# Sums of two groups of edges in one 36-wide strip, loads per four groups, and a weighing split in two

## The chip, the cores and the metric

One core of one Trainium2 chip runs the whole kernel. The metric is the device time of one execution in microseconds, the median of three runs.

## What is computed

One layer of a message-passing network on a graph: 6250 nodes of 160 numbers (64 scalars and 32 vectors of 3), 206250 edges sorted by their destination. The reference, cut to its core:

```python
x0 = node_input[:, :MUL0]                      # node_input = relu(layernorm(x))
x1 = node_input[:, MUL0:].reshape(N, MUL1, 3)
h = jax.nn.relu(edge_length_embedded @ W_fc1 * (1.0 / np.sqrt(N_BASIS))) * RELU_GAIN
w = h @ W_fc2 * (1.0 / np.sqrt(N_RADIAL))
w0, w1, w2, w3 = (w[:, :64], w[:, 64:128], w[:, 128:160], w[:, 160:192])
si0, si1 = _fctp_scalar_attr(x0, x1, a, W_si0, W_si1)
l0, l1 = _fctp_scalar_attr(x0, x1, a, W_l1_0, W_l1_1)
y0 = l0[edge_src]
y1 = l1[edge_src]
m0 = w0 * y0 * e0
m1 = (w1 * y0)[:, :, None] * e1[:, None, :]
m2 = (w2 * e0)[:, :, None] * y1
m3 = w3 * jnp.einsum('eud,ed->eu', y1, e1) * INV_SQRT3
s0 = jax.ops.segment_sum(m0, edge_dst, num_segments=N) * inv   # s1, s2, s3 likewise
...
return jnp.concatenate([out0, out1.reshape(N, 3 * MUL1)], axis=1)
```

The result is x plus this layer. `e0` and `e1` are the four attributes of an edge, `edge_length_embedded` its ten radial numbers.

## The kernel before

Everything is float32. The kernel has two stages. The node stage normalises the 6250 rows of x, multiplies them with the weights of `l0` and `l1`, and stores the rows of 160 numbers in a `table` in device memory; x itself stays in SBUF. The edge stage then goes through the edges in *groups* of 4 tiles of 128 edges (T = 4), 403 groups in all, four groups to a *turn* (G = 4), two turns to a *pair*; the loops of all engines run over pairs or turns. Five engines work on it, each with its own hand-written order, tied by semaphores:

- GpSimd gathers the rows of `table` by source node, one indirect DMA for each tile (128 rows of 640 bytes), four for each group, into `y[:, j]`, one of four buffers (`gather_group`, L381). It waits for the indices (`ld_idx`) once per two groups, and ahead of every group for the messages that used the same buffer four groups ago (`msg_done`).
- SyncE issues the loads from device memory (`load_half`): per two groups the radial rows (10 partitions x 1024, L239), the indices (L244) and the attributes (L248). It waits for TensorE, for gathers and for messages before a buffer is loaded again. Every eight groups it stores a block of the output.
- TensorE has a first layer `fc1` for group g (L887), the second layer `fc2` for group g-1 (L894), and `windows` for group g-2 (L922, L924).
- ScalarE does the relu between the two layers (L487).
- VectorE does the rest (`messages`): `which` compares each edge's destination with a strip of W = 32 nodes, a 0/1 tile (`hot[..., 0, :]`, L680); then it waits for the gather; `edge_dots` multiplies y1 and e1 (L656), `weigh` multiplies the 0/1 tile with the four attributes (L686, a row of 4 x 128 elements per partition), `sum_dots` sums (L661), and three products make the messages `msg` (L667, L672, L677).

`windows` sums the messages of a group by destination: `msg` is the stationary operand, the weighted strip `hot` the moving one, 128 columns for one part and 64 for the other, into a bank of PSUM of its own for each group (`ps_s[:, s]`, two in turn). Edges are sorted, so the 512 edges of a group reach only a short strip of nodes. `accumulate` (L742) adds the bank into `acc`, which holds the sums of all nodes in SBUF, at the strip's first node, in four additions (64 x 32, 64 x 96, 96 x 32 and 32 x 32 elements). It comes after the messages of the next group; the first node of the strip is read into a register by `base_of` (L745), once for each group. Two kinds of wait bind VectorE and TensorE: `accumulate` waits for `win_done`, and `windows` waits for `msg_done` and, for the bank, for `acc_done`.

Once in a pair of turns one block of 128 nodes is finished: ScalarE copies its sums, TensorE applies the last weights (`last_linear`, within `windows` of place j = 7), VectorE adds x (`finish`, L727).

Before the edge stage VectorE computes how far every destination lies from its group's first, and a flag: where a distance is 32 or more, or edges aren't in order, a slower general path is run. The first destinations are spread by a matmul with 404 columns (L869).

## Time and profile before

| | us |
|---|---|
| median of 3 runs | 2120.7 |
| the three runs | 2112.1 to 2124.83 |
| profiled execution, its time | 2121.36 |
| its span (first to last instruction) | 2119.6 |
| busy: TensorE | 2011.7 |
| busy: TensorE's weight loads | 1594.9 |
| busy: VectorE | 1681.0 |
| busy: GpSimd | 1571.5 |
| busy: ScalarE | 342.6 |

The mean granted clock of TensorE in that execution is 0.933 of full speed. PE stands for TensorE's matmuls, PEld for its weight loads, DVE for VectorE, ACT for ScalarE, POOL for GpSimd, SP for SyncE; an ending q means the queue (the engine's sequencer) rather than the unit. Lines L... are lines of the kernel. Busy time says how long an engine was at work, not whether anything waited for it; matmuls are pipelined, and the ends of their records are modelled. An interval between two starts is therefore a better measure than a duration. "Idle before" with a releaser says how long an engine stood still and what ended that; "issue" is idle time for which the profile shows no releaser. GpSimd's busy time in the edge stage is that of writing a gather's descriptors, not that of the transfer.

### The profile page before, as it was taken

The page shows a single profiled execution, that of the slowest core. Times are in us where ns is not written, and L with a number is a line of the kernel's source. Part 1 is how long each engine was busy: PE and PEld are TensorE (multiplying, and loading weights), DVE is VectorE, ACT ScalarE, POOL GpSimd, SP SyncE. Part 2 cuts the span into 40 slices and gives each one's busy share as a digit, 9 for nine tenths or more (in the row PEclk, how much of TensorE's full clock was granted, in tenths as well). Part 3 has the DMA queues.
Part 4 walks back from the last instruction along what each step waited for, and adds up shares of the span by engine and source line. Part 5 has one row for each costly group of instructions (what it writes and reads, how often), then busy time and mean ns, then how long its engine had stood idle before and what let it go on. Part 6 is the DMA issues. An engine that isn't in the chain of part 4 may idle for free.

```text
span 2119.6 us, 41982 instructions
## 1 busy us (share of the span) xinstructions
PE 2011.7 (95%) x11466; PEld 1594.9 (75%) x11466; DVE 1681.0 (79%) x4639; ACT 342.6 (16%) x636; POOL 1571.5 (74%) x1637
## 2 busy tenths in 40 slices
PE   6999999999999999999999999999999999999998
PEld 6776777787777777777778777877777777777777
DVE  5488888878888788878788878888788888888886
ACT  5211111111111111111111111111111111111111
POOL 6477777777777777777777777777777777777775
PEclk8699999989999899989998999999899999999998
DMA  5222222222222222222222222222222222222222
GB/s 149 71 72 71 73 73 73 73 74 74 73 74 73 72 74 73 74 73 74 73 74 72 73 75 73 72 73 75 73 72 75 73 73 74 73 72 74 72 74 57
DMA packets 160622, 158.30 MB, mean 75 GB/s; under 512 B 87570, under 2 KB 132534, under 8 KB 160602
## 3 DMA queue, kind: packets, MB, share of 16 engines
q0 software_dynamic: 77376, 132.16, 23.2%
q1 hardware_dynamic: 82088, 24.49, 5.0%
q10 hardware_dynamic: 1138, 1.43, 0.2%
q8 instruction: 8, 0.13, 0.0%
q14 instruction: 12, 0.10, 0.0%
HBM read 149.90 MB, written 8.03 MB: 75 GB/s over the span
## 4 chain that ended last, share of the span: by engine, by line
POOL 28%; issue 23%; DMA 21%; DVE 18%; PE 9%; POOLq 1%; DVEq 1%; ACT 0%; ACTq 0%; SPq 0%
POOL y L381 28%; DMA y<-table,idx 20%; DVE hot L686 6%; DVE msg L667 6%; DVE dot L661 4%; PE ps_s L922 2%; PE ps_w L894 2%; PE ps_s L924 1%; PE ps_h L887 1%; DVE dots L656 1%; PE ps_w L855 1%; DVE acc L742 0%; POOLq L390 0%; PE ps_h L844 0%; DVEq L745 0%
## 5 line engine op out<-in xcount | busy, mean ns | idle before, releaser
L381 POOL DMA_INDIRECT y<-table,idx x1612 | 1537.5, 954 | 525.2 <-issue 471.0
L894 PEld LDWEIGHTS ps_w<-w_fc,hr 100*128 100x128 f32 x3224 | 538.1, 197 | 331.1 <-issue 331.1
L894 PE MATMUL ps_w<-w_fc,hr 100*128 100x192 f32 x3224 | 661.7, 350 | 0.0
L922 PE MATMUL ps_s<-hot,msg 128*128 128x128 f32 x3216 | 480.8, 296 | 65.8 <-DVE msg L677 63.6
L922 PEld LDWEIGHTS ps_s<-hot,msg 128*128 128x128 f32 x3216 | 433.2, 205 | 109.6 <-DVE msg L677 104.9
L487 ACT ACTIVATE hr<-ps_h 100x512 f32<-100x512 f32 x403 | 240.6, 597 | 1671.7 <-PE ps_h L887 1671.7
L887 PE MATMUL ps_h<-rad,w_fc 10*100 10x512 f32 x806 | 462.8, 655 | 1.4 <-issue 1.4
L656 DVE TENSOR_TENSOR dots<-y,attr_sb 128x384 f32<-128x384 f32 x404 | 226.3, 560 | 267.2 <-DMA y<-table,idx 267.1
L924 PE MATMUL ps_s<-hot,msg 128*128 128x64 f32 x3216 | 427.4, 279 | 0.0
L924 PEld LDWEIGHTS ps_s<-hot,msg 128*128 128x128 f32 x3216 | 418.3, 203 | 0.0
L742 DVE TENSOR_TENSOR acc<-acc,ps_s 64x32 f32 (+1 forms) x1612 | 326.2, 202 | 72.6 <-PE ps_s L924 32.3
L667 DVE TENSOR_TENSOR msg<-ps_w,y 128x512 f32<-128x512 f32 x404 | 278.8, 690 | 22.2 <-PE ps_w L894 9.7
L686 DVE TENSOR_TENSOR hot<-hot,attr_sb 128x512 f32<-128x512 f32 x403 | 275.3, 683 | 0.0
L661 DVE TENSOR_REDUCE dot<-dots 128x128 f32<-128x384 f32 x404 | 235.6, 583 | 0.0
L672 DVE TENSOR_TENSOR msg<-ps_w,y 128x384 f32<-128x384 f32 x404 | 220.5, 546 | 0.0
L680 DVE TENSOR_TENSOR hot<-iota_w,dst_rel 128x128 f32<-128x128 f32 x403 | 117.7, 292 | 14.4 <-issue 1.6
L887 PEld LDWEIGHTS ps_h<-rad,w_fc 10*100 10x100 f32 x806 | 102.8, 165 | 31.0 <-issue 2.9
L677 DVE TENSOR_TENSOR msg<-ps_w,dot 128x128 f32<-128x128 f32 x404 | 112.9, 279 | 0.0
L446 ACT ACTIVATE hid<-xres,shift,rstd 128x160 f32 (+1 forms) x98 | 47.8, 509 | 0.5 <-DVE shift L567 0.5
L906 PE MATMUL ps_s<-w_out,fin_in 128*128 128x160 f32 x94 | 25.4, 354 | 14.2 <-DVE msg L677 14.2
L844 PE MATMUL ps_h<-ident,hid 128*128 128x128 f32 x49 | 18.3, 382 | 20.3 <-ACT hid L446 20.2
L727 DVE SCALAR_TENSOR_TENSOR xres<-ps_s,a_sb,xres 128x160 f32 x47 | 17.8, 378 | 22.0 <-PE ps_s L924 22.0
(83 smaller groups left out, 510.8 us busy)
## 6 DMA issues: line engine op xcount, KB each, us to landing
y<-table,idx POOLq DMA_INDIRECT x1612, 2.5
rad<-in_radial SPq DMA_DIRECT2D x202, 40.0 KB
xres<-in_x SPq DMA_DIRECT2D x7, 560.0 KB, 4.9
out<-xres SPq DMA_DIRECT2D x49, 80.0 KB
table<-y SPq DMA_DIRECT2D x6, 560.0 KB, 3.2
idx<-in_src SPq DMA_DIRECT2D x202, 4.0 KB
attr_sb<-in_attr SPq DMA_DIRECT2D x202, 16.0 KB
dst_i<-in_dst ACTq DMA_DIRECT2D x1, 808.0 KB, 7.2
```

Source lines behind the costliest of these rows:

```text
L381: nc.gpsimd.indirect_dma_start(out=y[:, j, t, :], out_offset=None, in_=table, in_offset=bass.IndirectOffsetOnAxis(ap=idx[:, j // HALF, col ...
L487: nc.scalar.activation(hr[:, s, :], ps_h[0:N_RADIAL, s, 0:GE], ACT.Relu, scale=K_RADIAL).then_inc(relu_done, 1)
L656: nc.vector.tensor_tensor(dots[:, lo:hi, :, :], vectors(j, lo, hi), attr_of(j, 1, 4, lo, hi).unsqueeze(3).to_broadcast([P, hi - lo, 3, MUL1]),
L661: nc.vector.tensor_reduce(dot[:, lo:hi, :], dots[:, lo:hi, :, :].rearrange("p t d u -> p t u d"), AX.X, ALU.add).then_inc(dot_done, 1)
L667: nc.vector.tensor_tensor(msg[:, s, lo:hi, 0:2 * MUL0].rearrange("p t (k u) -> p t k u", k=2), ps_w[:, s, lo:hi, 0:2 * MUL0].rearrange("p ...
L672: nc.vector.tensor_tensor(msg[:, s, lo:hi, 2 * MUL0:M - MUL1].rearrange("p t (d u) -> p t d u", d=3), ps_w[:, s, lo:hi, 2 * MUL0:NW - MUL1 ...
L686: nc.vector.tensor_tensor(hot[:, s, :, 1:V, :], hot[:, s, :, 0:1, :].to_broadcast([P, T, 4, W]), attr_of(j, 0, 4).unsqueeze(3).to_broadcas ...
L742: nc.vector.tensor_tensor(to, to, p[rows, cols].rearrange("p (v n) -> p v n", n=W), ALU.add).then_inc(acc_done, 1)
L887: nc.tensor.matmul(ps_h[0:N_RADIAL, j % 2, 0:GE], w_fc1[:, :], rad[:, j // HALF, (j % HALF) * GE:(j % HALF + 1) * GE], start=True, stop=Tr ...
L894: ins = nc.tensor.matmul(ps_w[:, s, t, 0:NW], hr[:, s, t * P:(t + 1) * P], w_fc2[:, :], start=True, stop=True)
L922: nc.tensor.matmul(ps_s[:, s, 0:4 * W], msg[:, s, t, 0:P], hot[:, s, t, 1:V, :], start=(t == 0), stop=(t == T - 1))
L924: ins = nc.tensor.matmul(ps_s[:, s, 4 * W:6 * W], msg[:, s, t, P:M], hot[:, s, t, 0:2, :], start=(t == 0), stop=(t == T - 1))
```

## The change

Three things are changed.

1. Sums of two groups (a *span*, 1024 edges) go into one bank of PSUM, over a strip of W = 36 nodes instead of 32, counted from the first destination of the span. `windows` starts a bank at an even group and goes on in it at the odd one; its products with 144 and 72 columns now alternate tile by tile, where four of 128 stood before four of 64. `accumulate` runs once for two groups, after the messages of the next even group. `which` of an even group waits for `windows` of the group two before, since `accumulate` no longer does that for it. The first nodes of the strips are loaded into registers four at a time, once for eight groups. The matmul that spreads them has 202 columns.
2. Indices and attributes of an edge come as five numbers in one array `edges`, loaded once per turn of four groups (128 partitions x 80 numbers), double-buffered by turns. The radial rows of a turn come in one load as four bands of ten partitions at 0, 32, 64 and 96 (106 partitions x 512); `w_fc1` is loaded four times to match. A gather takes its index from the array with five numbers for each edge. GpSimd waits for `ld_edge` once per turn and for `msg_done` once per two groups, for a count that is one group further on than the first of the two needs.
3. `weigh` is split: tiles 0 and 1 before the wait for the gather, tiles 2 and 3 after `edge_dots`.

The arithmetic per edge is the same. `last_linear` moves from the place j = 7 to j = 6.

The diff, cut to what is spoken of here:

```diff
-W = 32
+W = 36
...
+SPAN = 2
+SPANS = GROUPS // SPAN
...
+ROW = 32
...
-            def load_half(i, c, first):
-                k = i * 2 + c
+            def load_turn(i, c, first):
                 if not first:
-                    sp.wait_ge(fc1_done, (k - 1) * HALF)
+                    sp.wait_ge(fc1_done, (i - 1) * G)
                     sp.sem_inc(sp_passed, 1)
-                sp.dma_start(rad[:, c, :], radial[:, bass.ds(k * HALF * GE, HALF * GE)]).then_inc(ld_rad[c], 16)
+                sp.dma_start(rad[:, c, :], radial_rows[:, bass.ds(i * GE, GE)]).then_inc(ld_rad[c], 16)
                 if not first:
-                    for j in range(HALF * c, HALF * c + HALF):
-                        sp.wait_ge(gathered[j], i * (16 * T))
+                    sp.wait_ge(msg_done, (i - 1) * G * 4)
                     sp.sem_inc(sp_passed, 1)
-                sp.dma_start(idx[:, c, :], src[:, bass.ds(k * HALF * T, HALF * T)]).then_inc(ld_idx[c], 16)
-                if not first:
-                    sp.wait_ge(msg_done, (k - 1) * HALF * 4)
-                    sp.sem_inc(sp_passed, 1)
-                sp.dma_start(attr_sb[:, c, :, :], attr[:, bass.ds(k * HALF * T, HALF * T), :]).then_inc(ld_attr[c], 16)
-
-            for c in range(2):
-                load_half(0, c, True)
+                sp.dma_start(edge[:, c, :, :], edges[:, bass.ds(i * G * T, G * T), :]).then_inc(ld_edge[c], 16)
+
+            for i in range(2):
+                load_turn(i, i, True)
...
-            def gather_group(i, j, first, landed):
-                if j % HALF == 0:
-                    pool.wait_ge(ld_idx[j // HALF], i * 16 + 16)
-                if not first:
-                    pool.wait_ge(msg_done, (i * G + j - G + 1) * 4)
+            def gather_group(turn, c, j, first, landed):
+                i = turn * 2 + c
+                if j == 0:
+                    pool.wait_ge(ld_edge[c], turn * 16 + 16)
+                if not first and j % HALF == 0:
+                    pool.wait_ge(msg_done, (i * G + j - G + HALF) * 4)
                     pool.sem_inc(pool_passed, 1)
                 for t in range(T):
-                    col = (j % HALF) * T + t
                     nc.gpsimd.indirect_dma_start(
                         out=y[:, j, t, :], out_offset=None, in_=table,
-                        in_offset=bass.IndirectOffsetOnAxis(ap=idx[:, j // HALF, col:col + 1], axis=0),
+                        in_offset=bass.IndirectOffsetOnAxis(ap=edge[:, c, j * T + t, 0:1], axis=0),
                     ).then_inc(landed[t], 16)
...
-            act.dma_start(w_fc1[:, :], wf1).then_inc(ld_w, 16)
...
+            for j in range(G):
+                act.dma_start(w_fc1[j * ROW:j * ROW + N_BASIS, :], wf1).then_inc(ld_w, 16)
...
-                return attr_sb[:, j // HALF, (j % HALF) * T + lo:(j % HALF) * T + hi, a:b]
+                return edge[:, j // G, j % G * T + lo:j % G * T + hi, 1 + a:1 + b].bitcast(F32)
...
-            def weigh(g, j, s):
+            def weigh(j, s, lo, hi):
+                return nc.vector.tensor_tensor(hot[:, s, lo:hi, 1:V, :], hot[:, s, lo:hi, 0:1, :].to_broadcast([P, hi - lo, 4, W]),
+                                               attr_of(j, 0, 4, lo, hi).unsqueeze(3).to_broadcast([P, hi - lo, 4, W]), ALU.mult)
+
+            def messages(k, j, first):
+                g, s = k * (2 * G) + j, j % 2
+                i = k * 2 + j // G
+                if j % G == 0:
+                    dve.wait_ge(ld_edge[j // G], k * 16 + 16)
+                if j % SPAN == 0 and not first:
+                    dve.wait_ge(win_done, g - 1)
+                which(g, s)
                 dve.wait_ge(hot_done, g + 1)
-                nc.vector.tensor_tensor(hot[:, s, :, 1:V, :], hot[:, s, :, 0:1, :].to_broadcast([P, T, 4, W]),
-                                        attr_of(j, 0, 4).unsqueeze(3).to_broadcast([P, T, 4, W]), ALU.mult).then_inc(msg_done, 1)
-
-            def messages(i, j):
-                g, s = i * G + j, j % 2
-                if j % HALF == 0:
-                    dve.wait_ge(ld_attr[j // HALF], i * 16 + 16)
-                which(g, s)
-                dve.wait_ge(gathered[j], i * (16 * T) + 16 * T)
+                weigh(j, s, 0, T // 2)
+                dve.wait_ge(gathered[j % G], i * (16 * T) + 16 * T)
                 edge_dots(j)
-                weigh(g, j, s)
+                weigh(j, s, T // 2, T).then_inc(msg_done, 1)
                 dve.wait_ge(dots_done, g + 1)
...
-            def accumulate(g, s, base, first, block=None):
-
-                dve.wait_ge(win_done, g + 1)
+            def accumulate(span, s, base, first, block=None, done=None):
+
+                done = span * SPAN + SPAN if done is None else done
+
+                dve.wait_ge(win_done, done)
                 if block is not None:
                     finish(block, ps_s[:, s, FIN:FIN + C])
                 if not first:
-                    dve.wait_ge(acc_done, g * 4)
+                    dve.wait_ge(acc_done, span * 4)
...
-            def base_of(g):
-                return dve.value_load(base_i[0:1, bass.ds(g, 1)], min_val=0, max_val=N - 1)
+            def bases_of(at, n):
+                _, bases = nc.values_load_multi_w_load_instructions(
+                    base_i[0:1, bass.ds(at, n)], engines=[dve.engine], min_val=0, max_val=N - 1,
+                    skip_runtime_bounds_check_because="dst names rows of x, as in the reference's own sums")
+                return bases
 
             def windowed():
                 def pair(k, first, last_of_block):
+                    begin = 0 if first else 1
+                    bases = bases_of(k * G - begin, G - 1 + begin)
                     for j in range(2 * G):
-                        g = k * (2 * G) + j
-                        messages(k * 2 + j // G, j % G)
-                        if j >= 1 or not first:
-                            accumulate(g - 1, (j - 1) % 2, base_of(g - 1), first and j == 1,
+                        messages(k, j, first and j < 2)
+                        if j % SPAN == 0 and (j or not first):
+                            span, s = k * G + j // SPAN - 1, (j // SPAN - 1) % 2
+                            accumulate(span, s, bases[j // SPAN - 1 + begin], first and j == SPAN,
                                        k - LAG if last_of_block and j == 6 else None)
...
-            def fc1(i, j):
-
-                if j % HALF == 0:
-                    pe.wait_ge(ld_rad[j // HALF], i * 16 + 16)
-                nc.tensor.matmul(ps_h[0:N_RADIAL, j % 2, 0:GE], w_fc1[:, :], rad[:, j // HALF, (j % HALF) * GE:(j % HALF + 1) * GE],
-                                 start=True, stop=True).then_inc(fc1_done, 1)
+            def fc1(k, j):
+
+                c, at = j // G, slice(j % G * ROW, j % G * ROW + N_BASIS)
+                if j % G == 0:
+                    pe.wait_ge(ld_rad[c], k * 16 + 16)
+                nc.tensor.matmul(ps_h[0:N_RADIAL, j % 2, 0:GE], w_fc1[at, :], rad[at, c, :], start=True, stop=True).then_inc(fc1_done, 1)
...
-            def windows(g, s, first, block=None):
-
+            def windows(k, j, first, block=None):
+
+                g, s, bank = k * (2 * G) + j, j % 2, j // SPAN % 2
+                begins, ends = j % SPAN == 0, j % SPAN == SPAN - 1
                 pe.wait_ge(msg_done, g * 4 + 4)
-                if not first:
-                    pe.wait_ge(acc_done, (g - 1) * 4)
+                if begins and not first:
+                    pe.wait_ge(acc_done, (k * G + j // SPAN - 1) * 4)
                 if block is not None:
-                    last_linear(block, 0, ps_s[:, s, FIN:FIN + C])
+                    last_linear(block, 0, ps_s[:, bank, FIN:FIN + C])
                 for t in range(T):
-                    nc.tensor.matmul(ps_s[:, s, 0:4 * W], msg[:, s, t, 0:P], hot[:, s, t, 1:V, :], start=(t == 0), stop=(t == T - 1))
-                for t in range(T):
-                    ins = nc.tensor.matmul(ps_s[:, s, 4 * W:6 * W], msg[:, s, t, P:M], hot[:, s, t, 0:2, :], start=(t == 0), stop=(t == T - 1))
+                    nc.tensor.matmul(ps_s[:, bank, 0:4 * W], msg[:, s, t, 0:P], hot[:, s, t, 1:V, :],
+                                     start=(begins and t == 0), stop=(ends and t == T - 1), skip_group_check=True)
+                    ins = nc.tensor.matmul(ps_s[:, bank, 4 * W:6 * W], msg[:, s, t, P:M], hot[:, s, t, 0:2, :],
+                                           start=False, stop=(ends and t == T - 1), skip_group_check=True)
                 ins.then_inc(win_done, 1)
...
-                        if j >= 2 or not first:
-                            windows(g - 2, j % 2, first and j < 4, k - LAG if finish and j == 7 else None)
+                        if j >= 2:
+                            windows(k, j - 2, first and j < 6, k - LAG if finish and j == 6 else None)
+                        elif not first:
+                            windows(k - 1, 2 * G - 2 + j, False)
...
+    radial_rows = np.zeros(((G - 1) * ROW + N_BASIS, EP // G), np.float32)
+    for j in range(G):
+        radial_rows[j * ROW:j * ROW + N_BASIS] = radial.reshape(N_BASIS, -1, G, GE)[:, :, j].reshape(N_BASIS, -1)
+    numbers = np.concatenate([get["src"].astype(np.int32)[:, None], get["edge_attr_4"].astype(np.float32).view(np.int32)], axis=1)
...
-        "src": by_tile(get["src"], 0),
+        "edges": by_tile(numbers, 0),
```

On GpSimd, in the loop over the edge stage, this stands for two groups before. Each DMA row is one gather, `x3` three more of its kind; the ISA rows set a register.

```order
L377 ISA [waits ld_idx0]
L381 DMA y<-table,idx 128x160 [waits msg_done]
L381 DMA y<-table,idx 128x160 x3
L377 ISA
L381 DMA y<-table,idx 128x160 [waits msg_done]
L381 DMA y<-table,idx 128x160 x3
```

And this, for four groups, now:

```order
L367 ISA [waits ld_edge0]
L370 DMA y<-table,edge 128x160 [waits msg_done]
L370 DMA y<-table,edge 128x160 x7
L367 REGISTER_ALU
L370 DMA y<-table,edge 128x160 [waits msg_done]
L370 DMA y<-table,edge 128x160 x7
```

Four gathers behind one wait have become eight; nothing else moved on this engine.

On VectorE, in the same loop, this stands between the messages of one group (its comparison L680 first) and the next before; `acc` are the sums, `base_i` the strip's first node:

```order
L680 TENSOR_TENSOR hot<-iota_w,dst_rel 128x4x32
L656 TENSOR_TENSOR dots<-y,attr_sb 128x384 [waits gathered1]
L686 TENSOR_TENSOR hot<-hot,attr_sb 128x4x128 [waits hot_done]
L661 TENSOR_REDUCE dot<-dots 128x128 [waits dots_done]
...
L745 TENSOR_LOAD base_i
...
L742 ISA [waits acc_done,win_done]
L742 TENSOR_TENSOR acc<-acc,ps_s 64x32
...
L742 TENSOR_TENSOR acc<-acc,ps_s 64x3x32
...
L742 TENSOR_TENSOR acc<-acc,ps_s 96x32
...
L742 TENSOR_TENSOR acc<-acc,ps_s 32x32
```

And this now, for an odd group, which no `accumulate` follows, up to the comparison of the next even group:

```order
L672 TENSOR_TENSOR hot<-iota_w,dst_rel 128x4x36
L688 REGISTER_ALU
L677 TENSOR_TENSOR hot<-hot,edge 128x2x144 [waits hot_done]
L648 TENSOR_TENSOR dots<-y,edge 128x384 [waits gathered1]
L677 TENSOR_TENSOR hot<-hot,edge 128x2x144
L653 TENSOR_REDUCE dot<-dots 128x128 [waits dots_done]
L659 TENSOR_TENSOR msg<-ps_w,y 128x4x128 [waits fc2_done]
L664 TENSOR_TENSOR msg<-ps_w,y 128x4x96
L669 TENSOR_TENSOR msg<-ps_w,dot 128x4x32 [waits dot_done]
L672 ISA [waits win_done]
L672 TENSOR_TENSOR hot<-iota_w,dst_rel 128x4x36
```

The four additions and the load of the base went out from behind the odd group, one weighing became two, the first of them ahead of the wait for the gather, and a wait for `win_done` now stands ahead of the comparison of the even group.

## Rows read from the trace of the kernel before

**Rows 1.** The page: its first part (busy time by engine) and the head of its fourth, the chain that ended last.

```profile
PE 2011.7 (95%) x11466; PEld 1594.9 (75%) x11466; DVE 1681.0 (79%) x4639; ACT 342.6 (16%) x636; POOL 1571.5 (74%) x1637
...
POOL 28%; issue 23%; DMA 21%; DVE 18%; PE 9%; POOLq 1%; DVEq 1%; ACT 0%; ACTq 0%; SPq 0%
```

**Rows 2.** GpSimd: the gathers' group (busy, mean ns, idle before), and a row of its waits.

```profile
L381 POOL DMA_INDIRECT y<-table,idx x1612 | 1537.5, 954 | 525.2 <-issue 471.0 <-DVE msg L667 52.1 <-DVE hot L686 2.1
...
POOL y L381 <- DVE msg L667: 52.1, 171, 0.3
```

**Rows 3.** Timeline of GpSimd, first gathers and the last (start, duration, idle before).

```profile
75.27 1.17 POOL L381 DMA_INDIRECT y<-table,idx  x1 [34.57 <-issue]
76.75 0.95 POOL L381 DMA_INDIRECT y<-table,idx  x1 [0.30 <-issue]
...
96.75 0.95 POOL L381 DMA_INDIRECT y<-table,idx  x1 [0.30 <-issue]
...
2102.44 0.94 POOL L381 DMA_INDIRECT y<-table,idx  x1 [0.30 <-issue]
```

**Rows 4.** Timeline, two long gathers, and SyncE's load of indices before the second.

```profile
1034.95 1.28 POOL L381 DMA_INDIRECT y<-table,idx  x1 [0.30 <-issue]
...
1044.22 0.33 SPq L244 DMA_DIRECT2D idx<-in_src  x1
...
1045.28 1.21 POOL L381 DMA_INDIRECT y<-table,idx  x1 [0.30 <-issue]
```

**Rows 5.** Timeline, the last product of group 71 and the first gather of group 74.

```profile
446.42 0.28 DVE L677 TENSOR_TENSOR msg<-ps_w,dot 128x128 f32<-128x128 f32 x1
...
448.43 1.30 POOL L381 DMA_INDIRECT y<-table,idx  x1 [0.30 <-issue]
```

**Rows 6.** Timeline of VectorE: its first product, and a group that waits for nothing.

```profile
81.79 0.56 DVE L656 TENSOR_TENSOR dots<-y,attr_sb 128x384 f32<-128x384 f32 x1 [8.60 <-DMA y<-table,idx]
...
1044.31 0.29 DVE L680 TENSOR_TENSOR hot<-iota_w,dst_rel 128x128 f32<-128x128 f32 x1
...
1044.98 0.68 DVE L686 TENSOR_TENSOR hot<-hot,attr_sb 128x512 f32<-128x512 f32 x1
...
1047.47 0.90 DVE L742 TENSOR_TENSOR acc<-acc,ps_s 64x32 f32 x4
1048.41 0.29 DVE L680 TENSOR_TENSOR hot<-iota_w,dst_rel 128x128 f32<-128x128 f32 x1
```

**Rows 7.** Timeline of TensorE: a group at the half clock, one at the full.

```profile
1021.88 2.08 PE L922 MATMUL ps_s<-hot,msg 128*128 128x128 f32 x8 [0.53 <-DVE msg L677]
...
1030.16 1.91 PE L922 MATMUL ps_s<-hot,msg 128*128 128x128 f32 x8
...
1045.24 1.05 PE L922 MATMUL ps_s<-hot,msg 128*128 128x128 f32 x8
1046.13 1.00 PE L924 MATMUL ps_s<-hot,msg 128*128 128x64 f32 x8
...
1049.49 1.06 PE L922 MATMUL ps_s<-hot,msg 128*128 128x128 f32 x8
```

**Rows 8.** DMA issues: count, size of one, and median time to landing where known.

```profile
rad<-in_radial SPq DMA_DIRECT2D x202, 40.0 KB
xres<-in_x SPq DMA_DIRECT2D x7, 560.0 KB, 4.9
...
idx<-in_src SPq DMA_DIRECT2D x202, 4.0 KB
attr_sb<-in_attr SPq DMA_DIRECT2D x202, 16.0 KB
```

**Rows 9.** Timeline of the head: ScalarE's load, its first deviation, and the bases' matmul.

```profile
4.28 0.64 ACTq L433 DMA_DIRECT2D w_fc<-in_w_fc  x1
...
7.84 0.30 ACT L441 ACTIVATE std<-mean_var,eps 128x7 f32<-128x7 f32 x1 [1.07 <-DVE mean_var L558]
...
13.36 1.71 PE L869 MATMUL ps_w<-base_f,ones 1*128 1x404 f32 x2
```

122 lines of the change are left out of this document (61 added, 61 removed).

## The prediction

> **What bounds the kernel now.** I read the page first (share of each engine, then the chain that ended last), then the costliest groups, then who waited for whom on GpSimd, then the timelines, since busy shares alone mislead here. The page has TensorE busy for 95% of the span, which looks like the bound, yet the chain gives TensorE 9% and puts most of its time on GpSimd, "issue" and the gathers' transfers [rows 1]. The group of the gathers says why: 1612 indirect DMAs of 954 ns each are 1537.5 us, and the idle time ahead of them is 525.2 us, of which 34.57 is the wait before the first [rows 2, 3]. The reader is to see that the rest is no waiting: (525.2 - 34.6) / 1611 = 0.305 us for each, and where the list of waits names VectorE as the releaser, 171 times, the longest is still 0.3 us [rows 2]. So every gather starts 0.3 us after the one before, whoever was behind it. The timeline agrees: 16 steps from 76.75 to 96.75 are 1.25 us each [rows 3]. TensorE's busy share is high because its records overlap and because it runs slowly part of the time, not because anything waits for it.
>
> The span is thus three terms: 75.3 us before the first gather, 2102.44 - 75.27 = 2027.2 us to the start of the last, 17.2 us after it, in all 2119.6. The profiled execution took 2121.4 us, 1.8 more than its span, and lies 0.7 above the median of 2120.7, whose three runs go from 2112.1 to 2124.8. Of the 2027.2, 1611 x 1.25 = 2013.8 are the plain steps. The other 13.4 us are some 43 gathers that take 1.0 to 1.5 us, such as those at 1034.95 (1.28) and 1045.28 (1.21) [rows 3, 4].
>
> **Part by part.** *Gathers.* Their number, shape and form stay. The order shows eight in a row behind one wait where four stood; the register instruction between them goes once per group to once per two. Since the gap is 0.30 us within a group and across groups alike [rows 2, 3], this gives 0. The wait itself becomes one group stricter: ahead of an even group g the messages of g-3 must be done, not only those of g-4. Behind that waiting instruction stand eight gathers, and every engine's work behind them. Here the worst place of the trace: the messages of group 71 end at 446.42 + 0.28 = 446.70, and group 74's first gather starts at 448.43 [rows 5]. There 1.73 us are left; so this costs 0 as long as VectorE falls no further behind. Without that cover it costs the lag over 1.73.
>
> *VectorE.* A group without waiting takes 1048.41 - 1044.31 = 4.10 us, of which the four additions are 1048.41 - 1047.47 = 0.94 and weighing 0.61 [rows 6]. Additions once per two groups save 0.47. Weighing goes from 512 to 2 x 288 elements in a row: 12.5% of 0.61 is 0.08, plus one more instruction's start, between nothing and the 0.2 us that a small operation steps by in the additions (0.94 / 4 = 0.23); I take 0.06. Width 36 adds about 0.02 each to the comparison and the additions. In sum 4.10 - 0.47 + 0.14 + 0.03 = 3.80 us against a gather period of 5.03 (2027.2 / 403). The base loads move from every group to four in a row per eight; the trace hides them behind running operations, and doubled they would still fit in the 1.2 us of idle time. The comparison of an even group gets a wait for the windows of g-2; the additions of g-2 waited for just these in the same place before, so it is no later, and behind it stands only VectorE's own work on g. None of the saving reaches the end, since VectorE is not what the gathers wait for.
>
> *TensorE.* At the full clock a group takes 1049.49 - 1045.24 = 4.25 us, at the half clock 1030.16 - 1021.88 = 8.28 [rows 7]. The four products with 128 columns take 1.05 us [rows 7]; 144 columns add an eighth, 0.13 at most, 0.26 at the half clock. Those with 64 columns grow to 72; the bound is again an eighth, but I take 0, since eight of them take 1.00 us, as long as eight wider ones, and so don't hang on columns [rows 7]. Putting them alternately is what the last group does already. The four rows of partitions for the first layer (106 of them) change neither columns nor count. So 4.4 against 5.03 us: still not the bound, but what is left between stretches at the half clock shrinks from 0.78 to 0.65 a group.
>
> *Loads.* SP issues per four groups two DMAs instead of six. Each load is now two turns deep. The one for turn 19 waits for the messages of group 71, ended at 446.70; its first gather (group 76) starts 10.1 us after 448.43, so 11.8 us are left in the worst place, and the 560 KB of x land in 4.9 us [rows 5, 8]. It is hidden. What may change is the 13.4 us of long gathers. The long one at 1045.28 starts 1.06 us after SP's load of indices at 1044.22 [rows 4], and about half of the 43 start 0.9 to 1.1 us behind such a load. The issues fall from 3 x 202 + 49 to 2 x 101 + 49, so by their number 13.4 becomes 5.1. The bounds are 0 (all stalls go) and, by bytes, 28: 202 x 60 KB = 12.1 MB become 101 x (212 + 40) KB = 25.5 MB [rows 8]. I take the number, since the stalls follow the 4 KB load and not the larger ones.
>
> *Head and tail.* The broadcast of bases has 202 columns instead of 404, 0.8 us of the row of 1.71; three more small loads are issued by ScalarE ahead of its table load, at up to 0.64 each, of which 1.07 is covered by its wait for the statistics: +0.3 to +0.9 [rows 9]. Together 0, within 1 us. After the last gather the products are an eighth wider at the half clock: +0.2.
>
> Sum: 75.3 + 2013.8 + 5.1 + 17.4 + 1.8 = 2113.4; I say 2114.
>
> **Two rules that speak against it.** The gather at 76.75 took 0.95 us with VectorE idle until 81.79, and so did those with VectorE at work; busy or idle makes no difference to it [rows 3, 6]. The Trainium skill (SBUF — State Buffer, Who interferes with whom) has a VectorE instruction with two SBUF inputs contend with a GpSimd instruction that reads SBUF; by that rule two weighings instead of one would lengthen gathers. The trace doesn't show it.
> Neighbouring indices lay 4 bytes apart, now 20. The Trainium skill (GPSIMD Engine Reference, Performance pitfalls for Q7 kernels) says that reading SBUF with a step of more than 8 bytes costs half as much again per element. One gather takes one index of each partition, so the step should not be walked; no row can show it before the change. As a mechanism of this kernel it is a rival below.
>
> **Rivals.**
> *A: the long gathers stay or grow with the bytes.* The larger rows speak for it, the small load ahead of the one at 1045.28 against it. Time 2121 (as now) to 2136 (28 us of stalls).
> *B, slower: the stricter wait bites.* Place: GpSimd's wait ahead of an even group. It decides from a lag over 1.73 us more than now. One more group at the half clock adds 8.28 - 5.03 = 3.25, so 1.5 us are waited each time. The mean granted clock of 0.933 means 284 us at the half clock, at most 26 stretches of 11 us: 39 us, 2153. For it: wider products, less room to catch up. Against: VectorE is 0.3 us a group quicker, and one stretch as it is now does not reach.
> *C, slower: gathers by indices 20 bytes apart take longer.* Each 13 ns is 21 us, 1%; were all like the long one at 1034.95, 1612 x 0.33 = 532 us, 2646 [rows 4]. Against it: columns 0 to 3 of the indices start at different offsets now, and their gathers all take 0.94 or 0.95. By the page's half as much again, put on the whole 0.95 of a gather, an estimate would be 766 us more.
> *D, faster: the step of 1.25 us shrinks by 13 ns or more with fewer waits or less on VectorE.* Time 2093. Against: 0.30 us everywhere [rows 2].
> *E: the strip is too narrow and the other path runs.* In the reference's edges the largest distance in 1024 edges is 34, under 35.5; then the time would be several times as long. Next to nothing.
>
> **How the numbers follow.** Forecast 0.73 (own range 2108 to 2121), A 0.17, B 0.05, C 0.02, D 0.03. Predicted 2114. A measurement of this kernel tells 1% (21 us) from no change; faster by more means under 2099.5, which only D and a rest of the forecast give: 0.04. Slower means over 2141.9, B and half of C: 0.06. Within 1%: 0.90. Range: the forecast's 2108 less 6 for the spread of the runs, 2102; above, A to its middle and the spread, 2131.
>
> **What would show it.** Right: gathers still 0.95 with 0.30 between, over 1600 of them; no wait of GpSimd on messages over 0.3 us; the first at 75 us; fewer than 25 gathers over 1.0 us; VectorE busy down by some 100 us and its wait for gathers up; additions 804 instead of 1612. Wrong: a wait on messages of a microsecond or more (B), a plain gather over 0.96 us (C) or under 0.94 (D), or as many long gathers as now (A).

## The result and the profile after

The changed kernel takes 2156.3 us in the median of 8 runs (2149.7 to 2164.2). The kernel before took 2116.8 us in 8 runs beside it. The ratio is 1.0186, with a 95% interval of 1.0161 to 1.0211: 39.6 us slower, where 2114 and a range up to 2131 had been predicted. The profiled execution took 2160.0 us (span 2158.2).

The page of the kernel after, its first part, and the head of the chain that ended last:

```profile
PE 2041.0 (95%) x11466; PEld 1650.0 (76%) x11466; DVE 1604.0 (74%) x4237; ACT 342.4 (16%) x636; POOL 1605.5 (74%) x1637
...
POOL 34%; PE 18%; issue 18%; DVE 12%; DMA 11%; DVEq 2%; POOLq 0%; ACT 0%
```

The chain is still led by GpSimd, as in [rows 1], but TensorE's share of it doubled, from 9% to 18%. The gathers' group, then two rows of GpSimd's waits (total us, times, longest):

```profile
L370 POOL DMA_INDIRECT y<-table,edge x1612 | 1571.8, 975 | 531.0 <-issue 503.7 <-DVE msg L669 27.0 <-DVE hot L677 0.3
...
POOL y L370 <- issue: 503.7, 1541, 32.8
POOL y L370 <- DVE msg L669: 27.0, 70, 4.1
```

Against [rows 2] the mean gather went from 954 to 975 ns. The longest wait on messages is 4.1 us where it had been 0.3. Timeline of GpSimd, the first and last gathers, and between them the longest wait:

```profile
73.07 1.17 POOL L370 DMA_INDIRECT y<-table,edge  x1 [32.80 <-issue]
...
1932.23 0.95 POOL L370 DMA_INDIRECT y<-table,edge  x1 [4.15 <-DVE msg L669]
...
2142.12 0.95 POOL L370 DMA_INDIRECT y<-table,edge  x1 [0.30 <-issue]
```

By the same sum as in the prediction: first gather 73.07 instead of 75.27 (-2.2), from first to last start 2069.05 instead of 2027.17 (+41.9), behind it 16.1 instead of 17.2 (-1.1), together +38.6 of span. The plain step is still 1.25 us. What the steps take beyond 1611 x 1.25, called the step excess below, is 55.3 us instead of 13.4: 34.3 of the difference is longer gathers (1571.8 - 1537.5). Some 7 more are six gaps over the plain 0.3 us: the two longest, 5.7 us together, are put down to messages, the other four to "issue", and all six are gone where the stricter wait is loosened (e8 below). Gathers over 1.0 us are 242 instead of 46. So the loss is the term that the prediction had put at 5.1.

Where it comes from shows in a stretch of the changed kernel's timeline. Columns are start, duration, engine, and in brackets the idle time and what ended it:

```profile
1028.02 0.26 SPq L239 DMA_DIRECT2D rad<-in_radial_rows  x1
1028.26 0.95 POOL L370 DMA_INDIRECT y<-table,edge  x1 [0.30 <-issue]
...
1033.82 0.56 DVE L648 TENSOR_TENSOR dots<-y,edge 128x384 f32<-128x384 f32 x1 [4.48 <-DMA y<-table,edge]
1034.29 0.45 DVE L677 TENSOR_TENSOR hot<-hot,edge 128x288 f32<-128x288 f32 x1
1034.51 1.06 POOL L370 DMA_INDIRECT y<-table,edge  x1 [0.30 <-issue]
```

Two things are to be seen. First, the radial rows are loaded 0.24 us ahead of the group's last gather, and its rows come 5.56 us after that gather's start. Wherever VectorE waited for rows in the kernel before, they came after 2.56 us in the median, beside a load of radial numbers or not. Second, the next gather starts at 1034.51, while weighing runs until 1034.74, and takes 1.06 instead of 0.95.

The second is a rule of the whole trace. I sorted all 1612 gathers by what VectorE was doing at their start, and took the mean of their duration less 0.95 us. The last products (msg<-ps_w, dot) and the few instructions of finished blocks are left out of the table; they lengthen nothing either.

```
VectorE at the gather's start         before: gathers, excess   after: gathers, excess
weighing (hot<-hot, edge)             41, +0.267 us             221, +0.102 us
dots (dots<-y, edge)                  34, +0.072                136, +0.155
comparison (hot<-iota_w, dst_rel)      9, +0.024                123, +0.018
products with PSUM (msg<-ps_w, y)    391, -0.003                326, -0.003
sum of dots (one input)              348, -0.004                181, -0.003
additions, x4 (acc<-acc, ps_s)       374, -0.003                133, -0.003
idle                                 390, -0.003                405, -0.002
```

The three with both inputs in SBUF lengthen a gather, everything else doesn't. Of the 242 long gathers 241 start under one of the three, of the 46 in the kernel before 45; the exception is the first gather of either trace. The excess follows the end of that instruction: a gather is held until 0.13 us before it. This explains the two long gathers of [rows 4] too. At 1045.28 it is the weighing of [rows 6], and ahead of the one at 1034.95 stands this:

```profile
1034.73 0.68 DVE L686 TENSOR_TENSOR hot<-hot,attr_sb 128x512 f32<-128x512 f32 x1
```

The kernel before mostly escapes this by its rhythm. Rows land 2.56 us after the last gather's start, which is two steps of 1.25 and a little. So the dots start just behind a gather's start, dots and weighing end before the next, and nothing with two SBUF inputs lies over one. VectorE found the rows just landed (dots under 2.7 us behind the last gather's start) in 340 of 401 groups before, in 88 after.

### The profile page after: what moved, and what is told of

It is laid out like the page before. It is cut to its first block, busy times and chain, and to the rows that moved or that the text cites. A ratio compares the mean times of both kernels' runs of the same rounds, so it can differ in the third digit from the quotient of the medians.

```text
span 2158.2 us, 36443 instructions
## 1 busy us (share of the span) xinstructions
PE 2041.0 (95%) x11466; PEld 1650.0 (76%) x11466; DVE 1604.0 (74%) x4237; ACT 342.4 (16%) x636; POOL 1605.5 (74%) x1637
## 4 chain that ended last, share of the span: by engine, by line
POOL 34%; PE 18%; issue 18%; DVE 12%; DMA 11%; DVEq 2%; POOLq 0%; ACT 0%
POOL y L370 34%; DMA y<-table,edge 11%; PE ps_s L929 6%; PE ps_w L899 5%; PE ps_h L893 3%; PE ps_s L931 3%; DVE hot L677 3%; DVE dots L648 2%; DVE dot L653 2%; DVE msg L664 1%; DVE acc L740 1%; DVE msg L669 1%; DVE msg L659 1%; DVEq L743 1%; DVE hot L672 1%
## 5 line engine op out<-in xcount | busy, mean ns | idle before, releaser
L370 POOL DMA_INDIRECT y<-table,edge x1612 | 1571.8, 975 | 531.0 <-issue 503.7
L929 PE MATMUL ps_s<-hot,msg 128*128 128x144 f32 x3216 | 784.7, 328 | 86.5 <-DVE acc L740 56.7
L899 PE MATMUL ps_w<-w_fc,hr 100*128 100x192 f32 x3224 | 669.8, 353 | 0.8 <-ACT hr L479 0.8
L929 PEld LDWEIGHTS ps_s<-hot,msg 128*128 128x128 f32 x3216 | 543.7, 207 | 105.4 <-DVE acc L740 63.1
L931 PE MATMUL ps_s<-hot,msg 128*128 128x72 f32 x3216 | 577.8, 264 | 0.0
L931 PEld LDWEIGHTS ps_s<-hot,msg 128*128 128x128 f32 x3216 | 549.1, 206 | 0.0
L648 DVE TENSOR_TENSOR dots<-y,edge 128x384 f32<-128x384 f32 x404 | 225.2, 557 | 264.5 <-DMA y<-table,edge 263.6
L677 DVE TENSOR_TENSOR hot<-hot,edge 128x288 f32<-128x288 f32 x805 | 366.3, 455 | 14.0
L740 DVE TENSOR_TENSOR acc<-acc,ps_s 64x36 f32 (+3 forms) x808 | 169.0, 209 | 88.4 <-PE ps_s L931 68.7
L672 DVE TENSOR_TENSOR hot<-iota_w,dst_rel 128x144 f32<-128x144 f32 x403 | 124.3, 308 | 69.2 <-PE ps_s L931 37.4
L488 ACT ACTIVATE fin_in<-acc 128x512 f32 (+1 forms) x49 | 30.5, 623 | 8.2 <-DVE acc L740 8.2
```

What stands on the lines that cost most here:

```text
L370: nc.gpsimd.indirect_dma_start(out=y[:, j, t, :], out_offset=None, in_=table, in_offset=bass.IndirectOffsetOnAxis(ap=edge[:, c, j * T + t, ...
L648: nc.vector.tensor_tensor(dots[:, lo:hi, :, :], vectors(j % G, lo, hi), attr_of(j, 1, 4, lo, hi).unsqueeze(3).to_broadcast([P, hi - lo, 3, ...
L677: return nc.vector.tensor_tensor(hot[:, s, lo:hi, 1:V, :], hot[:, s, lo:hi, 0:1, :].to_broadcast([P, hi - lo, 4, W]), attr_of(j, 0, 4, lo, ...
L740: nc.vector.tensor_tensor(to, to, p[rows, cols].rearrange("p (v n) -> p v n", n=W), ALU.add).then_inc(acc_done, 1)
L899: ins = nc.tensor.matmul(ps_w[:, s, t, 0:NW], hr[:, s, t * P:(t + 1) * P], w_fc2[:, :], start=True, stop=True)
L929: nc.tensor.matmul(ps_s[:, bank, 0:4 * W], msg[:, s, t, 0:P], hot[:, s, t, 1:V, :], start=(begins and t == 0), stop=(ends and t == T - 1), ...
```

## The experiments

Twelve more kernels were run, each beside runs of the kernel before, which its ratio refers to. "Excess" is the step excess of the profiled execution alone, "long" the gathers over 1.0 us, "late" how often rows that VectorE waited for came over 3.0 us after the last gather's start.

```
kernel                          ratio to before (95%)    excess  long  late
before                          1                         13.4    46     1
changed                         1.0186 (1.0161-1.0211)    55.3   242    86
e1  changed, 112 rows           1.0060 (1.0042-1.0077)    25.5   137    35
e2  changed, weighing whole     1.0305 (1.0250-1.0360)    88.2   242   101
e3  both                        1.0117 (1.0084-1.0151)    37.1   145    49
e4  before + load of 106 rows   1.0437 (1.0401-1.0474)   129.4   299    75
e5  changed, radial as before   1.0053 (1.0031-1.0075)    32.0   128     9
e6  before, weighing on start   1.0801 (1.0762-1.0839)   173.5   641   167
e7  before, weighing between    1.0015 (0.9996-1.0034)    14.2    69     3
e8  changed, looser wait        1.0165 (1.0127-1.0203)    52.5   273    78
e9  before + load of 112 rows   1.0003 (0.9982-1.0023)    19.4    66     4
e10 e3, weighing last           1.0153 (1.0128-1.0177)    36.9    82   100
e11 before, weighing in halves  1.0054 (1.0034-1.0074)    24.0   221     3
e12 e5, halves between starts   0.9971 (0.9954-0.9987)     3.9    23     9
```

The theories on the 1.9%: T1, the load of 106 partitions delays rows and so throws VectorE out of its rhythm; T2, the half of weighing ahead of the wait meets the gathers' starts by itself; T3, the stricter wait and the wider strip.

### The number of rows in a load (e1, e4, e9)

e1 pads the radial rows with six rows of zeros:

```diff
-        rad = sb("rad", [(G - 1) * ROW + N_BASIS, 2, GE])
+        rad = sb("rad", [112, 2, GE])
-    radial_rows = np.zeros(((G - 1) * ROW + N_BASIS, EP // G), np.float32)
+    radial_rows = np.zeros((112, EP // G), np.float32)
```

> The changed kernel, with the radial rows padded from 106 to 112 partitions (six rows of zeros that no product reads); nothing else. Theory T1: a load of 106 partitions is spread over few DMA engines (2 divides 106, 16 does not), holds back the gathers issued beside it (they land 5.5 us after their start instead of 2.55), and so puts VectorE out of step. By T1 the gathers near the load land after about 2.6 us, long gathers (over 1.0 us) fall from 242 to under 80, and the ratio to the kernel before is 1.000 (0.997 to 1.004), some 2112 to 2122 us. Theory T2: the first half of weighing, ahead of the wait, runs over the starts of gathers whatever the loads do; then the ratio stays at 1.015 or above. Theory T3: the stricter wait and the wider strip cost it; also 1.015 or above.

Measured: 1.0060. Two thirds of the loss are gone: far below what T2 and T3 forecast. But T1 had forecast at most 1.004 and under 80 long gathers, and 137 are left. e4 puts such a load of 106 rows into the kernel before, and e9 the same with 112:

```diff
                 sp.dma_start(rad[:, c, :], radial[...]).then_inc(ld_rad[c], 16)
+                if not first and c == 0:
+                    sp.wait_ge(ld_spare, i * 16 - 16)
+                    sp.dma_start(spare_in[:, 0, :], spare_rows[:, bass.ds(i * GE, GE)]).then_inc(ld_spare, 16)
```

> The kernel before with one more load per four groups, of 106 partitions by 512 numbers of a spare array into a tile that nothing reads (work added, no result changed). T1: this load alone brings the loss: gathers issued beside it land after about 5.5 us, long gathers rise from 46 to over 150, ratio 1.010 to 1.020. T2 and T3: the loads are hidden, ratio 1.000 to 1.003.

> The kernel before with the same spare load per four groups as in the run with 106 partitions, but of 112 (224 KB instead of 212; work added, no result changed). T1 (it is the number 106, which leaves the transfer to few of the 16 DMA engines, and not the load or its bytes): rows land after 2.6 to 3 us, ratio 1.000 to 1.010 instead of 1.044. Rival (bytes and one more load of SP do it): 1.035 or above, since it moves 6% more bytes.

Measured: 1.0437 and 1.0003. The load of 106 rows costs 4.4%, over twice what T1 forecast; that of 112 rows, with more bytes, costs nothing. SyncE's queue in e4 and then in e9 (packets, MB, share of 16 DMA engines' time), each with the gathers' group:

```profile
q1 hardware_dynamic: 92888, 46.20, 7.8%
...
L389 POOL DMA_INDIRECT y<-table,idx x1612 | 1616.9, 1003 | 558.7 <-issue 502.0 <-DVE hot L694 23.7 <-DMA idx<-in_src 23.0
```

```profile
q1 hardware_dynamic: 94888, 47.44, 8.7%
...
L389 POOL DMA_INDIRECT y<-table,idx x1612 | 1543.5, 958 | 522.3 <-issue 480.9 <-DVE msg L675 34.4 <-DMA idx<-in_src 2.7
```

The packets tell how a load is spread. The kernel before has 82,088 of them. The 100 added loads make 108 packets each with 106 rows, and 128 with 112. With one packet for each row, 2 are left over in the first and 16 in the second. The Trainium skill (DMA: Bandwidth & Descriptors, Why a DMA increments its semaphore by 16 and not by 1) says that each engine that takes part adds one write of its own for the semaphore, and that a load is spread over the largest number of engines up to 16 that divides its slowest dimension: 2 for 106 and 16 for 112. The counts agree. So do the packets' times. The 106 packets of such a load run from 0.9 to 6.3 us behind its issue (changed kernel, medians), so for 5.4 us, with 1.8 of them under way in the mean; 112 of them run from 1.0 to 2.3 us, with 9.8 under way (e1). The shares of time say the same: (7.8% x 2228.9 - 5.0% x 2119.6) x 16 = 1086 us, 10.9 us for each load of 106 rows, which over two engines is an estimate of 5.4 us each. My reading is that a gather's rows that go through the two busy engines wait behind this; the profile doesn't show it packet by packet, but the landings fit. In groups whose last gather starts from 1.5 us before the load's issue to 3 us behind it, rows that VectorE waited for come after 5.16 us (median, changed kernel), 5.38 (e4), 2.67 (e1) and 2.60 (e9); in the other groups after 2.55 to 2.63 in all four. In e3 and e10, which also have 112 rows, they come after 3.0 us beside a load; why is open.

### Weighing whole again (e2, e3)

```diff
-                weigh(j, s, 0, T // 2)
                 dve.wait_ge(gathered[j % G], i * (16 * T) + 16 * T)
                 edge_dots(j)
-                weigh(j, s, T // 2, T).then_inc(msg_done, 1)
+                weigh(j, s, 0, T).then_inc(msg_done, 1)
```

e3 has the 112 rows as well.

> The changed kernel with weighing as one instruction behind the wait for the gathers again; nothing else. T1: the load of 106 partitions stays, so VectorE still falls out of step: ratio 1.012 to 1.020. T2 (the half of weighing ahead of the wait is what meets the starts of gathers): ratio 1.004 or below, long gathers under 80. T3 (stricter wait, wider strip): 1.015 or above.

> The changed kernel with both: radial rows padded to 112 partitions and weighing as one instruction behind the wait. T1: as the run with 112 rows alone, 0.995 to 1.003. T2: as the run with whole weighing alone. If both causes add, this one alone comes to 1.000 or below. T3: 1.015 or above even here.

Measured: 1.0305 and 1.0117. T2 falls as the cause of the 1.9%: without the early half it is slower, by 1.2% and 0.6%. But T1's own ranges (up to 1.020 for e2, up to 1.003 for e3) were too low as well, so something beside the loads costs time here. The timeline of e3 shows what:

```profile
1031.53 0.75 DVE L678 TENSOR_TENSOR hot<-hot,edge 128x576 f32<-128x576 f32 x1
1032.13 0.97 POOL L371 DMA_INDIRECT y<-table,edge  x1 [0.30 <-issue]
```

With 36 columns weighing takes 0.75 us instead of 0.68 and ends 1.36 us behind a gather's start; with 32 it ended at 1.23 (both from the medians of groups in step). The next start is at 1.25. Here the gather at 1032.13 is 0.02 us longer; over the trace 295 gathers start under weighing and are 0.075 us longer in the mean, 22 us. So the wider strip pushes weighing over a start, and the halves mend that. This much of T3 is right: where weighing is whole, the strip has a price.

### The wait of GpSimd (e8)

```diff
-                if not first and j % HALF == 0:
-                    pool.wait_ge(msg_done, (i * G + j - G + HALF) * 4)
+                if not first:
+                    pool.wait_ge(msg_done, (i * G + j - G + 1) * 4)
```

> The changed kernel with GpSimd's wait ahead of every group again, for the messages of g-4, instead of ahead of every second for g-3. Theory T1: the stricter wait costs only the 7 us that the trace of the changed kernel shows, ratio to the kernel before 1.013 to 1.018. Theory T3 (the stricter wait is the cause): 1.005 or below.

Measured: 1.0165, not to be told from 1.0186. No wait of GpSimd on VectorE is over 0.3 us now, but the excess is still 52.5 us, all of it in longer gathers. The wait's part of T3 falls. What waited before doesn't come back as time: the gathers' busy time is 4.6 us larger instead (1576.4 against 1571.8).

### The radial loads as before (e5)

The two loads of 10 partitions by 1024 numbers return; the load of indices with edge data and all else stay.

```diff
-                sp.dma_start(rad[:, c, :], radial_rows[:, bass.ds(i * GE, GE)]).then_inc(ld_rad[c], 16)
+                sp.dma_start(rad[:, c, :], radial[:, bass.ds(n * HALF * GE, HALF * GE)]).then_inc(ld_rad[c], 16)
```

> The changed kernel with the radial numbers loaded as before (10 partitions by 1024 numbers, twice per four groups); all else as changed. The runs so far leave two parts of the change's loss: with 112 partitions instead of 106 the ratio went from 1.019 to 1.006. Theory T1, sharpened: what is left there comes from the 224 KB in one load, which still holds rows back a little (landing 2.6 to 3.0 us instead of 2.56), so that VectorE's two-input instructions meet starts of gathers; with the load as before rows land after 2.56 us, the step excess is 15 us or less, ratio 0.998 (0.995 to 1.001). Rival: the strip, the halves of weighing and the wait cost the rest; ratio stays at 1.004 or above.

Measured: 1.0053, as with 112 rows. The sharpened T1 is wrong: rows are late only 9 times, yet half a per cent stays. So a second cause is left that has nothing to do with the radial loads.

### One instruction on and off a start (e6, e7)

Both move one line of the kernel before, and add no work. In e6 weighing stands behind the vector products, in e7 behind the dot products.

```diff
                 edge_dots(j)
-                weigh(g, j, s)
...
                 vector_products(j, s)
+                weigh(g, j, s)
                 dve.wait_ge(dot_done, g + 1)
                 dot_products(s)
```

> The kernel before with one line moved: weighing stands behind the vector products instead of ahead of the sum of the dots. No work is added. Against the gathers' starts every 1.25 us it would run from some 2.4 to 3.0 us after the start of the dots, across the start at 2.5. Theory of contention (a gather that starts while VectorE runs an instruction with two SBUF inputs is held until 0.1 us before that one's end): one gather in four is 0.3 to 0.45 us longer, 400 x 0.3 to 0.45 = 120 to 180 us, ratio 1.04 to 1.09. Rival (long gathers come from the loads or from something else): ratio 0.998 to 1.003.

> The kernel before with weighing moved one line further, behind the dot products: from some 2.7 to 3.25 us after the start of the dots, between the gathers' starts at 2.5 and 3.75. Same work and same end of the messages as in the run where it stands on a start. Theory of contention: few gathers are hit, ratio 1.00 to 1.01, below the other run by over 0.03. Rival: both runs alike.

Measured: 1.0801 and 1.0015. Timeline of e6, where weighing lies over a gather's start:

```profile
1005.59 0.55 DVE L672 TENSOR_TENSOR msg<-ps_w,y 128x384 f32<-128x384 f32 x1
1006.05 0.68 DVE L686 TENSOR_TENSOR hot<-hot,attr_sb 128x512 f32<-128x512 f32 x1
1006.21 1.34 POOL L381 DMA_INDIRECT y<-table,idx  x1 [0.30 <-issue]
```

And of e7, where it starts 0.05 and 0.11 us behind one:

```profile
1004.15 0.95 POOL L381 DMA_INDIRECT y<-table,idx  x1 [0.30 <-DVE msg L672]
1004.20 0.68 DVE L686 TENSOR_TENSOR hot<-hot,attr_sb 128x512 f32<-128x512 f32 x1
...
1009.16 0.95 POOL L381 DMA_INDIRECT y<-table,idx  x1 [0.30 <-issue]
1009.27 0.68 DVE L686 TENSOR_TENSOR hot<-hot,attr_sb 128x512 f32<-128x512 f32 x1
```

The same instruction costs the gather 0.39 us or nothing, by whether it starts 0.16 us ahead of it or 0.05 us behind. In e6, 359 gathers start under weighing, 0.384 us longer each: 138 of 173.5 us. This is the cause shown by itself. The Trainium skill (SBUF — State Buffer, Who interferes with whom) has the rule: a VectorE instruction with two SBUF inputs contends with a GpSimd instruction that reads SBUF, and whoever issues second is blocked. These runs agree, with the hold ending 0.13 us before VectorE's record does. The same section tells of a probe in which `tensor_tensor` did not stall a DMA, and infers that writing descriptors is not touched by it; here a `tensor_tensor` holds GpSimd's gathers back, and the measurement decides.

### The halves alone, and where to put weighing (e11, e10, e12)

e11 is the kernel before with weighing in halves as the change has them.

> The kernel before with weighing in halves around the wait, the third part of the change alone. By the offsets in the trace of before the first half leaves the busy stretch behind the dots, so all that follows comes 0.26 us earlier: the comparison from 3.69 to 3.98 us after a start instead of from 3.95 to 4.24, over the start at 3.75. Theory of contention: one gather in four is held by about 0.05 to 0.13 us, ratio 1.005 to 1.025. Rival (moving half of the weighing off the path costs nothing): 0.998 to 1.002.

Measured: 1.0054, so T2 is right in this: the halves by themselves have a price, though a small one. Timeline of e11:

```profile
1034.58 0.29 DVE L680 TENSOR_TENSOR hot<-iota_w,dst_rel 128x128 f32<-128x128 f32 x1
1034.90 0.42 DVE L685 TENSOR_TENSOR hot<-hot,attr_sb 128x256 f32<-128x256 f32 x1
1035.12 1.02 POOL L381 DMA_INDIRECT y<-table,idx  x1 [0.30 <-issue]
...
1040.11 0.29 DVE L680 TENSOR_TENSOR hot<-iota_w,dst_rel 128x128 f32<-128x128 f32 x1
1040.19 1.03 POOL L381 DMA_INDIRECT y<-table,idx  x1 [0.30 <-issue]
```

Half of weighing less in the busy stretch brings the comparison from 3.95 to 3.75 us behind a start, where a gather starts too. 244 gathers begin under it and are held by 0.055 us in the mean. VectorE became earlier, and landed on a start. That e1 and e5 keep about as much (0.6 and 0.5%) doesn't make it the same loss: of the 32.0 us excess of e5, gathers under the comparison are 4.9, under the dots 8.9, and under weighing 12.6.

e10 is e3 with weighing behind the dot products.

> The changed kernel with 112 partitions of radial rows, and weighing as one instruction behind the dot products, in every group. By the offsets read from the runs before (from a start of a gather: weighing of 0.75 us from 2.61 to 3.36, the comparison from 4.3 to 4.6 in even groups and from 3.36 to 3.67 in odd ones) nothing with two SBUF inputs lies over the starts at 2.5, 3.75 or 5.0 while VectorE is in step. Theory (what 112 partitions left, 0.6%, is the comparison and the halves of weighing lying over starts): step excess falls from 25 us to under 16, ratio 0.998 (0.995 to 1.001). Rival (the rest is the strip, the wait or the load): 1.004 or above.

Measured: 1.0153; this expectation was wrong. Timeline of e10:

```profile
1075.72 0.75 DVE L678 TENSOR_TENSOR hot<-hot,edge 128x576 f32<-128x576 f32 x1
1075.76 1.53 POOL L371 DMA_INDIRECT y<-table,edge  x1 [0.30 <-issue]
1076.39 0.93 DVE L740 TENSOR_TENSOR acc<-acc,ps_s 64x36 f32 x4
```

In odd groups weighing starts 2.65 us behind a gather's start, as I had read; in even ones the scalar products begin 0.51 us behind the sum of dots instead of 0.62, and it starts at 2.48, ahead of the one at 2.50 (the additions behind it show that the group is an even one). Of the gathers over 1.05 us under weighing, 63 are in even groups and 2 in odd. I had taken one row of offsets for both. Why the even groups are 0.1 us quicker there is open. The profiled execution is the fastest of the seven, 10.8 us under their median, so the excess in the table is low for this kernel.

e12 takes both into account. It is e5 with the first half behind the dots, at 0.6 us, and the second behind the dot products, at 2.73 us in even groups and 2.89 in odd ones, so 0.2 us clear of any start:

```diff
-                weigh(j, s, 0, T // 2)
                 dve.wait_ge(gathered[j % G], i * (16 * T) + 16 * T)
                 edge_dots(j)
-                weigh(j, s, T // 2, T).then_inc(msg_done, 1)
+                weigh(j, s, 0, T // 2)
...
                 dot_products(s)
+                weigh(j, s, T // 2, T).then_inc(msg_done, 1)
```

> The changed kernel with the radial numbers loaded as before, and its halves of weighing laid between starts: the first behind the dots (0.6 to 1.05 us after a start of a gather), the second behind the dot products (2.75 to 3.2 in even groups, 2.85 to 3.3 in odd ones), the comparison then at 3.3 to 3.6 or behind the additions from about 3.95. Theory of contention: in step nothing with two SBUF inputs lies over a start, only VectorE's lag behind stretches at the half clock is left, step excess 10 to 18 us (32 with the halves around the wait), ratio 0.998 (0.995 to 1.001). Rival (0.5% is the price of the strip or of the two-turn loads, wherever weighing stands): 1.004 or above.

Measured: 2111.1 us in the median of 12 runs against 2118.5 of the kernel before, ratio 0.9971 (0.9954 to 0.9987): the first that is faster than both. The ratio is as expected; the excess fell further than the 10 to 18 us forecast. The gathers' group of e12, and a stretch of its timeline:

```profile
L380 POOL DMA_INDIRECT y<-table,edge x1612 | 1527.8, 948 | 523.1 <-issue 509.7 <-DVE hot L687 13.1 <-DVE msg L669 0.3
...
1008.10 0.95 POOL L380 DMA_INDIRECT y<-table,edge  x1 [0.30 <-issue]
1008.34 0.28 DVE L679 TENSOR_TENSOR msg<-ps_w,dot 128x128 f32<-128x128 f32 x1
1008.53 0.45 DVE L687 TENSOR_TENSOR hot<-hot,edge 128x288 f32<-128x288 f32 x1
1008.90 0.30 DVE L682 TENSOR_TENSOR hot<-iota_w,dst_rel 128x144 f32<-128x144 f32 x1
1009.35 0.95 POOL L380 DMA_INDIRECT y<-table,edge  x1 [0.30 <-DVE hot L687]
```

The excess is 3.9 us, 23 gathers are long, and the mean is 948 ns. The step of 1.25 us is nearly all that is left. Against e5 only the place of the halves differs, and it is worth 0.8%.

## Why the prediction was wrong

The step that failed is the term of the long gathers: 13.4 us that were to become 5.1: "I take the number, since the stalls follow the 4 KB load and not the larger ones." They became 55.3. Its reason was a coincidence. 24 of the 46 long gathers do start 0.9 to 1.1 us behind a load of indices, but so do 164 gathers that are not long, while 45 of the 46 start under a two-input instruction of VectorE. What ran on VectorE at 1045.28 was weighing, from 0.30 us before to 0.38 behind it.

- *The rule that was dismissed.* The prediction had the right rule in hand and set it aside, since gathers took 0.95 us with VectorE idle or at work. It compared with "at work" as a whole, where the rule speaks only of two SBUF inputs, and what counts is the gather's start. [rows 4] and the row of weighing at 1044.98 in [rows 6] held the answer: 1044.98 + 0.68 lies over 1045.28.
- *Loads hidden.* Right for the data itself: no engine waits for the radial rows or the edge data. Wrong for what lies beside them. The load of 106 rows is under way for 5.4 us instead of 1.3, and the gathers' rows come 2.6 us later. e4 against e9 shows it, at 4.4% against nothing. The bound of 28 us "by bytes" was no bound for this.
- *How 3 us in one group become long gathers.* VectorE is late, so TensorE waits for its additions (row below: 56.7 us), and the granted clock is 0.921 instead of 0.933. VectorE then runs through several groups without its pause at the landing (it waits for rows 156 times instead of 339), and its two-input instructions drift over the starts. That the loads start it is shown by e1, e4 and e9; the way through backlog and clock is read from the traces, not tried by itself. The group of the windows' products in the changed kernel (busy, mean ns, idle time and its releasers):

```profile
L929 PE MATMUL ps_s<-hot,msg 128*128 128x144 f32 x3216 | 784.7, 328 | 86.5 <-DVE acc L740 56.7 <-DVE msg L669 29.0
```

- *The halves.* Put at a price on VectorE of 0.06 us and nothing for the end. Their price is 0.5% by e11, since they move the comparison onto a start there; with the wide strip they pay for themselves (e3 against e1).
- *Rival B, the stricter wait.* Priced at 39 us; the waits came, six of them and some 7 us, and taking them away gives nothing that can be measured (e8).
- *Rival A* named the growth of long gathers with bytes, up to 2136. The term was right; its cause and its size were not.
- *Rivals C and D.* The plain gather is 0.95 us with indices 20 bytes apart, in every run: no price. Nor did less work on VectorE shrink the step.
- *What held.* The bound by the gathers and the step of 1.25 us; the head (-2.2 us) and tail (-1.1) nearly; additions 808 instead of 1612 (the 804 forecast left out one strip), and VectorE 77 us less busy where some 100 were forecast. Its wait for gathers, forecast to grow, did not: 264 us instead of 267. TensorE's group at the full clock takes 4.36 us instead of 4.25 (two first-layer products, below), where 4.4 was forecast:

```profile
1013.36 1.10 PE L893 MATMUL ps_h<-rad,w_fc 10*100 10x512 f32 x2
...
1017.72 1.10 PE L893 MATMUL ps_h<-rad,w_fc 10*100 10x512 f32 x2
```

The parts of the 1.9%: 1.3% are the 106 rows (e1). The other 0.6% go once the halves stand between starts (e12 against e5). Which of VectorE's three two-input instructions starts that loss in e1 and e5 isn't shown. The strip of 36 nodes, the sums over two groups and the joint load of indices and attributes cost nothing that is left over: e12 has them all and is 0.3% faster than before. It lacks the joint radial load, but with 112 rows that makes no difference that can be measured (e1 against e5).

## What to carry to other kernels

Where GpSimd issues gathers at a steady beat, lay VectorE's instructions with two SBUF inputs between their starts: read the offsets of each from the trace, for even and odd rounds apart, and look again after every edit that makes VectorE shorter. Give a load that runs beside gathers a number of partitions that 16 divides, even at the price of rows of zeros (tried here for 112 against 106), and count its packets to see over how many engines it went. When a few instructions of a group are longer than the rest, sort all of them by what the other engines do at their start before believing in the nearest neighbour.

## What was not expected of the hardware

- A gather is held only if VectorE's two-input instruction has begun before it. 0.16 us ahead costs 0.39 us, 0.05 us behind costs nothing (e6, e7), and VectorE's own instruction takes 0.68 us in both. Right at the start the roles change: over the traces of all kernels, an instruction that begins from 0.02 us ahead of a gather's start to 0.02 behind it never holds the gather, and takes up to some 0.05 us longer itself. From 0.06 us ahead on it is always the gather that is held, if more than 0.13 us of the instruction are left. So the gather blocks VectorE only for a moment at its start, and VectorE blocks the gather for nearly its whole length.
- Six rows of zeros more make a load that costs 4.4% beside gathers into one that costs nothing (e4, e9), though it is 6% larger.
- The granted clock doesn't tell which kernel is faster. It is 0.975 in e12 and 0.864 in e4, but also 0.965 in e3, which is slower than the kernel before with its 0.933.
